# Two of the four stores of each turned job on ScalarE's queue, nine filling matmuls in place of ten, and a new order of the work

**Profiler page.** One profiled execution on the slowest core, in us unless ns is written; L12 is line 12 of the kernel. 1 busy time (PEld: TensorE's weight loads), 2 busy tenths in 40 slices (PEclk: granted clock), 3 DMA queues, 4 the chain that ended last, 5 costly groups with the idle time before them and its releaser, 6 DMA issues.

```text
span 119.0 us, 3094 instructions
## 1 busy us (share of the span) xinstructions
PE 114.3 (96%) x1088; PEld 100.7 (85%) x1088; DVE 94.6 (80%) x312; ACT 78.0 (66%) x193; POOL 78.5 (66%) x168
## 2 busy tenths in 40 slices
PE   6999899999999999999999999999899999999991
PEld 2459789898998999889989999999789999898890
DVE  1969999977697999888899799698595895956762
ACT  4168677769689786996569586686365666745420
POOL 4189445563889998899798899889969945400000
PEclk9999999999999999999999999999999999999999
DMA  2891010243345302552463445757563110001004
GB/s 83 237 240 17 0 50 24 44 88 95 89 82 142 94 0 73 136 143 37 65 163 97 72 91 137 207 107 201 133 131 82 49 45 0 6 10 40 0 0 132
DMA packets 25863, 10.24 MB, mean 86 GB/s; under 512 B 13160, under 2 KB 25720, under 8 KB 25848
## 3 DMA queue, kind: packets, MB, share of 16 engines
q1 hardware_dynamic: 25848, 10.05, 34.9%
HBM read 5.97 MB, written 4.07 MB: 84 GB/s over the span
## 4 chain that ended last, share of the span: by engine, by line
PE 77%; SPq 7%; DMA 5%; DVE 4%; issue 2%; ACT 1%; DVEq 0%
PE ps_ffn L1282 15%; PE ps_ffn L1281 15%; PE ps_attn L1364 5%; PE ps_attn L1282 4%; PE ps_attn L1281 4%; PE ps_attn L1358 4%; PE ps_ffn L1293 4%; PE ps_ffn L1294 4%; DMA prob_t<-turned_probs 4%; PE ps_ffn L1248 3%; PE ps_ffn L1247 3%; SPq L352 3%; PE ps_attn L1340 2%; PE ps_attn L1332 2%; PE ps_attn L1323 2%
## 5 line engine op out<-in xcount | busy, mean ns | idle before, releaser
L1282 PE MATMUL ps_ffn<-h_lo,w 128*128 128x256 f16 x192 | 43.2, 273 | 0.0
L1281 PE MATMUL ps_ffn<-h_hi,w 128*128 128x256 f16 x192 | 43.2, 272 | 0.0
L1282 PEld LDWEIGHTS ps_ffn<-h_lo,w 128*128 128x128 f16 x192 | 18.8, 98 | 2.6
L1281 PEld LDWEIGHTS ps_ffn<-h_hi,w 128*128 128x128 f16 x192 | 18.8, 98 | 2.2
L654 ACT ACTIVATE h_hi<-ps_ffn 128x512 f16<-128x512 f32 x24 | 14.2, 593 | 8.4 <-PE ps_ffn L1282 8.4
L648 ACT ACTIVATE h_hi<-ps_ffn 128x512 f16<-128x512 f32 x26 | 15.2, 598 | 5.9 <-PE ps_ffn L1248 5.7
L936 DVE SCALAR_TENSOR_TENSOR h_lo<-ps_ffn,h_hi 128x512 f16<-128x512 f32 x26 | 17.4, 680 | 1.5 <-ACT h_hi L648 1.4
L943 DVE SCALAR_TENSOR_TENSOR h_lo<-ps_ffn,h_hi 128x512 f16<-128x512 f32 x24 | 15.9, 673 | 1.4 <-ACT h_hi L654 1.4
L512 POOL TENSOR_TENSOR ln_rstd<-ln_var,neg_half 128x2 f32<-128x2 f32 x20 | 14.0, 700 | 1.7
L1294 PE MATMUL ps_ffn<-w,h_lo 128*128 128x128 f16 x104 | 13.0, 219 | 0.0
L1293 PE MATMUL ps_ffn<-w,h_hi 128*128 128x128 f16 x104 | 13.0, 219 | 0.0
(11 more groups left out here) (125 smaller groups left out, 282.0 us busy)
## 6 DMA issues: line engine op xcount, KB each, us to landing
turned_blocks<-turned SPq DMA_DIRECT2D x36, 32.0 KB, 1.6
xt_rows<-turned_blocks SPq DMA_DIRECT2D x9, 128.0 KB, 2.3
neighbours<-v_rows SPq DMA_DIRECT2D x8, 128.0 KB, 2.1
v_above<-neighbours SPq DMA_DIRECT2D x8, 128.0 KB, 2.2
v_below<-neighbours SPq DMA_DIRECT2D x8, 128.0 KB, 2.3
out_y<-x_sb SPq DMA_DIRECT2D x7, 128.0 KB, 1.8
turned_probs<-prob_turned SPq DMA_DIRECT2D x16, 48.0 KB, 2.1
prob_t<-turned_probs SPq DMA_DIRECT2D x4, 192.0 KB, 2.6
```

Source lines behind the costliest of these rows:

```text
L1281: nc.tensor.matmul(dst, w, h1_hi[c][:, j], start=(j == 0), stop=False)
L1282: last = nc.tensor.matmul(dst, w, h1_lo[c][:, j], start=False, stop=(j == FB - 1))
```

**Old kernel.**

| | before |
|---|---|
| median of 3 runs | 120.22 us (119.84 to 120.36) |
| the profiled execution's own time | 120.76 us |
| its span | 119.0 us |
| TensorE matmul (PE) busy | 114.3 us, 96% |
| VectorE (DVE) busy | 94.6 us, 80% |
| ScalarE (ACT) busy | 78.0 us, 66% |
| GpSimd (POOL) busy | 78.5 us, 66% |
| block stores to `turned_blocks`, sync queue | 36 issues, 0.43 us each in the middle |
| probability stores to `turned_probs`, sync queue | 16 issues |

**Computes.**

```python
def ffn(x):                                  # k0 256x512, k1 512x512, k2 512x128
    h = concatenate([x, -x], axis=-1)
    h = relu(s0 * (h @ sign(k0))) * 2
    h = relu(s1 * (h @ sign(k1))) * 2
    return s2 * (h @ sign(k2))

def attn(x):
    q, k, v = split(x @ W_qkv + b_qkv, 3, axis=-1)
    A = softmax(causal(q @ k.T / sqrt(128)))
    C = w0 * v_prev + w1 * v + w2 * v_next   # v of the row before, the row, the row after
    return A @ C - diagonal(A)[:, None] * (w2 * v_next)

x = x + 0.5 * ffn(layernorm(x))
x = x + attn(layernorm(x))
x = x + 0.5 * ffn(layernorm(x))
```

**Modification.** The sync queue issues the stores of quarters 0 and 1 of each turned job, and ScalarE's queue those of quarters 2 and 3, in two new functions that are called from ScalarE's list. `WARM_UP` goes from 10 to 9. The lists of all five engines are put in another order, and the list of turned jobs with them. `DIAG_LOADED` gives way to another switch, `DIAG_SUMMED`, which is off and adds no instruction.

```diff
-WARM_UP = 10
+WARM_UP = 9
...
+SYNC_PARTS = 2
...
-TURNED = [(1, 4), (1, 5), (1, 6), (1, 7), (2, 0), (2, 1), (3, 3), (3, 4), (2, 2), (2, 3), (3, 5), (2, 4), (3, 6)]
+TURNED = [(1, 4), (1, 6), (1, 5), (1, 7), (2, 0), (2, 1), (3, 3), (2, 2), (3, 4), (2, 3), (3, 5), (2, 4), (3, 6)]
...
             def keep_blocks(job):
...
-                for q in range(Q):
+                for q in range(SYNC_PARTS):
...
             def keep_probs(job):
...
-                for q in range(Q):
+                for q in range(SYNC_PARTS):
...
         @block.scalar
...
+            def keep_late_blocks(job):
+                i = turn_number(job)
+                act.wait_ge(turn_done, i + 1)
+                if i >= TURN_SEMS:
+                    act.wait_ge(blocks_moved[i % TURN_SEMS], 80 * (i // TURN_SEMS))
+                for q in range(SYNC_PARTS, Q):
+                    nc.scalar.dma_start(turned_blocks[i, :, q].rearrange("(b r) k -> r b k", r=R),
+                                        turned[ffn_copy(job)][R * q:R * q + R].rearrange("r b t j -> r b (t j)")).then_inc(blocks_moved[i % TURN_SEMS], 16)
+
+            def keep_late_probs(job):
+                i = prob_turn(job[2])
+                act.wait_ge(turn_done, i + 1)
+                if i >= TURN_SEMS:
+                    act.wait_ge(blocks_moved[i % TURN_SEMS], 80 * (i // TURN_SEMS))
+                for q in range(SYNC_PARTS, Q):
+                    nc.scalar.dma_start(turned_probs[job[2], :, :, q].rearrange("(b r) m j -> r m b j", r=R),
+                                        prob_turned[attn_copy(job)][R * q:R * q + R]).then_inc(blocks_moved[i % TURN_SEMS], 16)
...
             softmax_exp(attn(5))
+            keep_late_blocks(ffn2(3))
+            keep_late_probs(attn(5))
+            h1_hi_half(ffn2(2), 0)
```

More of the change, by code:

```diff
@@ L441, in _ @@
             load_turned(ffn2(1))
+            load_neighbours(attn(4))
             load_probs(attn(3))
-            load_neighbours(attn(4))
-            keep_probs(attn(4))
             keep_values(attn(5))
             keep_blocks(ffn2(2))
+            keep_probs(attn(4))
+            load_turned(ffn2(2))
+            load_neighbours(attn(5))
             load_probs(attn(4))
             keep_blocks(ffn2(3))
-            load_turned(ffn2(2))
-            load_neighbours(attn(5))
+            keep_probs(attn(5))
+            load_turned(ffn2(3))
             keep_values(attn(6))
-            load_turned(ffn2(3))
-            keep_probs(attn(5))
-            load_neighbours(attn(6))
             load_probs(attn(5))
             store(ffn2(0))
+            load_neighbours(attn(6))
+            keep_blocks(ffn2(4))
             keep_values(attn(7))
-            keep_blocks(ffn2(4))
-            store(ffn2(1))
-            load_neighbours(attn(7))
             load_turned(ffn2(4))
             keep_probs(attn(6))
+            load_neighbours(attn(7))
+            store(ffn2(1))
             load_probs(attn(6))
+            store(ffn2(3))
             store(ffn2(2))
-            store(ffn2(3))
+            store(ffn2(6))
             store(ffn2(4))
-            store(ffn2(6))
             store(ffn2(5))
@@ L553, in add_diagonal, with pick_diagonal @@
                 nc.gpsimd.tensor_tensor(x_sb[:, b], x_sb[:, b], diag_term[a][:], ALU.subtract).then_inc(diag_added[a], 1)
+            def pick_diagonal(job):
+                a, n, b, c = job[0] - FFN_SLOTS, job[1], job[2], attn_copy(job)
+                pool.wait_ge(probs_ready[a], T * (n + 1))
+                if n > 0:
+                    pool.wait_ge(diag_summed, T * (b - ATTN_SLOTS + 1))
+                nc.gpsimd.tensor_tensor(diag_block[a][:], prob[c][:, 0:3:2], ident[:].unsqueeze(1).to_broadcast([P, T, P]),
+                                        ALU.mult).then_inc(diag_picked, 1)
             def make_w1_block(j):
@@ L690, in softmax_exp, with sum_diagonal @@
                                          scale=-1.0, accum_out=prob_sum[c][:, i:i + 1]).then_inc(probs_ready[a], 1)
+            def sum_diagonal(job):
+                a, n, c = job[0] - FFN_SLOTS, job[1], attn_copy(job)
+                act.wait_ge(diag_picked, job[2] + 1)
+                for i in range(T):
+                    nc.scalar.activation(diag_terms[a][:, i], diag_block[a][:, i], ACT.Identity,
+                                         accum_out=prob_diag[c][:, i:i + 1]).then_inc(diag_summed, 1)
+            def keep_late_blocks(job):
[14 more added lines that the diff above has]
+                                        prob_turned[attn_copy(job)][R * q:R * q + R]).then_inc(blocks_moved[i % TURN_SEMS], 16)
             def copy_prob_t(job):
@@ L737, in _ @@
             h1_hi_half(ffn1(0), 0)
+            split_hi_xt(ffn1(1))
             h1_hi_half(ffn1(0), 1)
-            split_hi_xt(ffn1(1))
+            h1_hi_half(ffn1(1), 0)
+            h1_hi_half(ffn1(1), 1)
             sign_w0()
+            h2_hi_half(ffn1(0), 0)
+            h2_hi_half(ffn1(0), 1)
+            ln_apply(ffn1(4))
+            split_hi_xt(ffn1(2))
+            h2_hi_half(ffn1(1), 0)
+            keep_late_blocks(ffn1(4))
+            h1_hi_half(ffn1(2), 0)
             shift_projections()
-            h1_hi_half(ffn1(1), 0)
@@ L756, in _ @@
[L756 to L761, removed]
-            copy_mixed(attn(0))
-            ln_apply(ffn1(6))
+            split_hi_xt(ffn1(3))
+            split_hi_xt(ffn1(4))
+            h2_hi_half(ffn1(2), 0)
+            ln_apply(attn(0))
+            h2_hi_half(ffn1(2), 1)
+            h1_hi_half(ffn1(3), 0)
+            copy_xt(attn(0))
+            ln_apply(ffn1(6))
@@ new lines, in _ @@
+            h1_hi_half(ffn1(3), 1)
+            copy_v(attn(0))
+            ln_apply(ffn1(5))
+            h1_hi_half(ffn1(4), 0)
+            copy_mixed(attn(0))
+            h1_hi_half(ffn1(4), 1)
+            ln_apply(attn(1))
+            h2_hi_half(ffn1(3), 0)
+            keep_late_blocks(ffn1(6))
+            copy_xt(attn(1))
+            keep_late_blocks(ffn1(5))
+            h2_hi_half(ffn1(3), 1)
+            copy_v(attn(1))
+            softmax_exp(attn(0))
+            copy_mixed(attn(1))
@@ L764, in _ @@
             ln_apply(ffn1(7))
-            h2_hi_half(ffn1(3), 0)
-            split_hi_xt(ffn1(4))
+            h2_hi_half(ffn1(4), 0)
+            ln_apply(attn(2))
             split_hi_xt(ffn1(5))
[L768 to L776, removed]
+            copy_prob_t(attn(0))
@@ L777, in _ @@
+            h2_hi_half(ffn1(4), 1)
+            split_hi_xt(ffn1(6))
+            keep_late_blocks(ffn1(7))
             h1_hi_half(ffn1(5), 0)
-            h2_hi_half(ffn1(4), 0)
-            split_hi_xt(ffn1(6))
+            copy_xt(attn(2))
+            softmax_exp(attn(1))
             h1_hi_half(ffn1(5), 1)
[L781 to L784, removed]
+            ln_apply(attn(3))
+            h1_hi_half(ffn1(6), 0)
@@ L785, in _ @@
+            copy_v(attn(2))
             copy_prob_t(attn(1))
-            ln_apply(attn(3))
+            split_hi_xt(ffn1(7))
+            h1_hi_half(ffn1(6), 1)
             h2_hi_half(ffn1(5), 0)
+            ln_apply(ffn2(0))
             copy_mixed(attn(2))
-            copy_v(attn(2))
-            h1_hi_half(ffn1(6), 0)
-            split_hi_xt(ffn1(7))
             copy_xt(attn(3))
+            h2_hi_half(ffn1(5), 1)
+            keep_late_blocks(ffn2(0))
             copy_v(attn(3))
-            ln_apply(ffn2(0))
@@ L818, in _ @@
             ln_apply(ffn2(2))
-            copy_xt(attn(5))
+            copy_v(attn(5))
+            softmax_exp(attn(4))
+            keep_late_blocks(ffn2(2))
+            keep_late_probs(attn(4))
+            h1_hi_half(ffn2(1), 0)
             h2_hi_half(ffn2(0), 0)
-            copy_v(attn(5))
             ln_apply(attn(6))
             copy_mixed(attn(5))
-            h1_hi_half(ffn2(1), 0)
+            h2_hi_half(ffn2(0), 1)
+            copy_xt(attn(6))
+            split_hi_xt(ffn2(2))
+            h1_hi_half(ffn2(1), 1)
             ln_apply(ffn2(3))
-            h1_hi_half(ffn2(1), 1)
-            copy_xt(attn(6))
-            h2_hi_half(ffn2(0), 1)
+            softmax_exp(attn(5))
+            keep_late_blocks(ffn2(3))
+            keep_late_probs(attn(5))
+            h1_hi_half(ffn2(2), 0)
             copy_v(attn(6))
-            softmax_exp(attn(5))
+            copy_mixed(attn(6))
+            h1_hi_half(ffn2(2), 1)
             h2_hi_half(ffn2(1), 0)
-            split_hi_xt(ffn2(2))
             ln_apply(attn(7))
+            split_hi_xt(ffn2(3))
             h2_hi_half(ffn2(1), 1)
-            split_hi_xt(ffn2(3))
-            copy_mixed(attn(6))
+            ln_apply(ffn2(4))
             copy_xt(attn(7))
-            h1_hi_half(ffn2(2), 0)
-            h1_hi_half(ffn2(2), 1)
-            ln_apply(ffn2(4))
+            softmax_exp(attn(6))
+            keep_late_blocks(ffn2(4))
             copy_v(attn(7))
             h1_hi_half(ffn2(3), 0)
-            softmax_exp(attn(6))
+            copy_mixed(attn(7))
```

(158 more changed lines are left out.)

232 lines of the change are left out of this document (103 added, 129 removed).

**Outcome.** Slower: a run takes 1.6% more time than it did.

The changed kernel took 122.73 us in the median, beside 120.29 us for the kernel before: 1.65% slower, ratio 1.0165 with a 95% interval of 1.0114 to 1.0216. An execution that took over 1.5% more than the quickest of its kernel is left out of a ratio, so a ratio can differ from the quotient of two medians. The profiled execution took 121.48 us, with a span (first to last instruction in the trace) of 119.7 us; it is the quickest of the four that were timed (121.48 to 124.55 us).

What follows compares the result with a forecast made beforehand. The prediction took TensorE to bound the kernel, leaving only its little idle time to win. Its sum was 120.2 - 0.4 - 0.3 + 0.2 = 119.7 us, with a range of 118.6 to 121.3 us.

Steps and rivals of the forecast that it cites:

- the two gains in the sum: The sync queue's wait before attend, -0.4 us, and one filling matmul less at the start, -0.3 us.
- The reordered queues absorb most of 12.7 us of issuing on ScalarE; +0.2 us.: On ScalarE, nine block and four probability pairs add 12.7 us of issuing, delaying activations; mostly absorbed, +0.2 us allowed.
- The wait for the late probabilities goes, -0.4 us.: Between 75 and 90 us TensorE lacks 0.45 us; moving two of four stores off the sync queue removes it, -0.4 us.
- One filling matmul less, -0.3 us.: At the start, one filling matmul of 0.445 us less brings later work forward; part is given back, -0.3 us.
- The strongest rival: ScalarE, held at stores for unfinished VectorE transpositions, delays activations at several places by half a microsecond each: 121.3 us; slower, 0.28.

**Why the prediction was wrong.**

The prediction was 119.7 us, faster; the kernel took 122.73 us in the median, ratio 1.0165 (1.0114 to 1.0216). The main cause of the slower time is two costs of nearly equal size: the stores on ScalarE's queue, which cost 0.92% where they were added alone, and the new order of the lists, which cost 1.05% where ScalarE issued nothing. The first was priced far too low, the second was not priced, and of the two gains in the sum one was read from a single execution and isn't seen in the usual one.

- **"The reordered queues absorb most of 12.7 us of issuing on ScalarE; +0.2 us."** This is the step that failed first. With half of the stores on ScalarE and everything else as before, the kernel took 121.39 us beside 120.36 us, ratio 1.0092 (1.006 to 1.0125): 1.0 us, five times the term. The place was wrong too. The prediction looked at 30 to 45 us, where ScalarE was busiest, and expected three pairs of stores there; in the changed kernel two started there, 1.8 us of issuing, and a third at 29.6 us, and TensorE lost nothing. What the trace of the kernel with the stores alone shows is a pair of probability stores that holds ScalarE's queue for 1.53 us in one piece from 64.6 us on: ScalarE's compute stood still for 1.57 us, and TensorE then waited 0.8 us for a copy. In this trace the unbroken piece of issuing, and what stood right behind it, decided, and not how full the engine was.
- **The order was taken as free.** The prediction gave the new lists no term, only the task of absorbing. With no store on ScalarE in either kernel, and two stores of each turned job left out of both (the loads read the input instead), the new order measured 1.0084 (1.0038 to 1.013) and the old one 0.9979 (0.9954 to 1.0005): 1.05%, about 1.3 us. The new order had nine filling matmuls to the old one's ten there, which favours it by about 0.2%. It also kept ScalarE's stops for transpositions that VectorE hadn't finished, 0.8 and 0.5 us in its trace; they were not taken out alone, so their part of the 1.05% is open.
- **"The wait for the late probabilities goes, -0.4 us."** The wait of 0.4 us at 83 us was read from one execution, of 120.76 us, and taken off a median of 120.2 us. In the trace of the kernel before with nothing changed but one small load at the start, which took 120.07 us, the same load of probabilities landed after 3.5 us instead of 4.31 us and TensorE lost nothing between 75 and 90 us. The same holds for the trace with one filling matmul less. So the usual execution has no sign of such a gain to be had. The changed kernel has a wait of 0.2 us for such a load, and loses 0.32 us more between 60 and 75 us, for the low part of turned rows.
- **"One filling matmul less, -0.3 us."** Nothing speaks against it. Nine in place of ten, alone, gave a ratio of 0.9981 (0.9956 to 1.0007), a gain of 0.2 us that isn't clear of zero. The first product came 0.57 us earlier; VectorE, which feeds TensorE at 14 us, gave part of that back.
- **The strongest rival, "ScalarE held at a store for a transposition that VectorE hasn't finished, 121.3 us".** The direction and the engine were right, and the reason was right in part. In the changed kernel all four pairs of probability stores started 0.02 to 0.03 us after the end of their transposition. In its two longest stops, of 2.63 and 2.25 us, ScalarE waited 0.5 and 0.2 us for VectorE, and the rest went into issuing. With the stores added in the old order, where the longest such stop was 1.57 us, it waited for no transposition there, and the cost of 0.92% was there all the same.

The two costs, 0.92% and 1.05%, make 2.0%, and the change measured 1.65% (1.14% to 2.16%). That they meet is in part luck: in two of the changed kernel's four executions 1.5 us more than usual lie outside the span, where no trace reaches, and no run explains them. By the spans alone the change costs about 1 us, less than the two costs together.

What the new order lost is its room for late transfers. With all stores on the sync queue it took 128.74 us, where the old order took 120.36 us with the same stores on the same queue. ScalarE then waited 12.9 us for turned rows, where it waits 2.4 us in the old order, and TensorE waited 3.1 us for low parts of turned rows and 2.8 us for probabilities. The split hides most of this, and puts a new link in: the load of probabilities stands in the sync queue behind a store of v, which waits for a copy on ScalarE, which waits behind two stores (0.59 + 0.90 us). That the old order hides late arrivals behind other work is the plain reading, but no run varied it. With loads that no longer waited for any store, the time was 122.09 us, ratio 1.0139 (1.007 to 1.0208), not clearly less, and this link was still in the chain.

The Trainium skill, in "DMA: Bandwidth & Descriptors", section "Issuing engines are not separate DMA queues", says that starting transfers from several engines saves only the sequencer's time to initiate them, which it calls usually small beside the transfer. The traces agree with the first half: a probability store landed after 2.1 us in the median before, and after 2.3 us (sync queue) and 2.4 us (ScalarE's) in the changed kernel, so the transfers themselves gained nothing. As to the second, a pair of probability stores took ScalarE's queue 1.3 to 1.9 us, against these 2.4 us from issue to landing, which isn't small for an engine that has activations to run.

What stays open is which waits carry the new order's 1% when ScalarE issues nothing. The executions behind its ratio lay between 120.3 and 122.0 us, and the one with a trace was among the quickest, so the trace shows little of the loss. Slow products on VectorE were suspected; cutting their columns from 128 to 16 left them nearly as slow and the time higher (ratio 1.0205), which decides nothing for them.

**What to carry to other kernels.**

Price a transfer that moves to a computing engine's queue by its longest unbroken stretch of issuing, by what it has to wait for, and by what stands right behind it in that engine's list, and not by the engine's share of busy time. An order of work tuned around one transfer schedule is part of the change: give it a term of its own, and ask for each load how long before its use it lands. Where both are changed, measure them apart: stores in the old order, and the new order without the stores. And before a wait of some tenths of a microsecond is booked as a gain, look for it in a second execution.

**What the runs showed of the hardware that was not expected.**

- Single issues can take far longer than the middle one. The profile of the stores, before (sync queue alone) and after (both queues; ns min/median/max):

```profile
L352 SPq DMA_DIRECT2D turned_blocks<-turned x36: 318/432/1211, 21.1 to 83.2; - x36
L372 SPq DMA_DIRECT2D turned_probs<-prob_turned x16: 581/620/702, 56.4 to 87.9; - x16
```

```profile
L378 SPq DMA_DIRECT2D turned_probs<-prob_turned x8: 581/618/1030, 57.0 to 87.1; - x8
L722 ACTq DMA_DIRECT2D turned_probs<-prob_turned x8: 587/652/1270, 57.0 to 87.1; - x8
```

  The medians hardly move. Single probability stores reach 1.03 and 1.27 us instead of 0.70 us with two queues, but a block store took 1.21 us with one queue too, so the second queue isn't shown to be the cause.

- The same product of VectorE, 128 x 128 from SBUF to SBUF, takes 283 ns in the median in the old order and 708 ns in the new one, before and after:

```profile
L984 DVE CUSTOM_DVE_ANT_0 diag_block<-prob,ident x16: 269/283/760, 36.6 to 97.1; 128x128 f32<-128x128 f32 x16
```

```profile
L1030 DVE CUSTOM_DVE_ANT_0 diag_block<-prob,ident x16: 271/708/807, 34.5 to 91.1; 128x128 f32<-128x128 f32 x16
```

  The timeline of the kernel after shows what a slow one meets. In the first pair of lines the product starts while GpSimd is inside an operation on 128 x 256, in the second pair both start together:

```profile
42.95 0.73 POOL L536 TENSOR_TENSOR prev_mid<-prev,mid 128x256 f32<-128x256 f32 x1
...
43.04 0.79 DVE L1030 CUSTOM_DVE_ANT_0 diag_block<-prob,ident 128x128 f32<-128x128 f32 x1
43.76 0.87 POOL L538 TENSOR_TENSOR conv_next<-prev_mid,conv_next 128x256 f32<-128x256 f32 x1
...
43.76 0.28 DVE L1030 CUSTOM_DVE_ANT_0 diag_block<-prob,ident 128x128 f32<-128x128 f32 x1
```

  The slow product ends 0.15 us after GpSimd's operation. So do all products over 0.5 us, four of the kernel before and ten of the kernel after: each started inside such an operation and ended 0.14 to 0.15 us behind its end. With 16 columns in place of 128, thirteen of the sixteen ended 0.02 to 0.04 us behind the end of such an operation, and the shortest took 0.16 us. Where both started together, the product took 0.28 us and GpSimd's operation 0.87 instead of 0.73 us. The length of the product is thus set by the GpSimd operation that it starts in, and the new order makes more of them meet. VectorE's extra 3.2 us of busy time are these products: 8.7 us of them instead of 5.2 us.
